# Row maximum of attention scores: two reductions and a scaled join, against two accumulating tensor-scalar passes

## The chip, the cores and the metric

The kernel runs on one core of a Trainium2 chip. The metric is the device time of one execution in microseconds (us). Five engines work side by side: TensorE (PE) multiplies matrices into the eight PSUM banks, VectorE (DVE) and ScalarE (ACT) read PSUM and write SBUF, GpSimd (POOL) works in SBUF, and SyncE (SP) issues most transfers. Each engine runs its own instructions in order, and the engines wait for each other on semaphores.

## What is computed

The reference is a transformer block: a layer norm, sixteen-head attention, and a feed-forward part with 32 routed experts and a shared one; all of it is added to the input. Only the attention matters here:

```python
scores = jnp.einsum('bqhk,bshk->bhqs', Q, K) / jnp.sqrt(d_head)
attn = jax.nn.softmax(scores, axis=-1)
out_h = jnp.einsum('bhqs,bshk->bqhk', attn, V)
```

There are 2 batches, 16 heads of width 64, and 2048 queries and keys in each batch, all in fp32. The softmax subtracts the maximum of each row before the exponential, so a row's 2048 scores must all be seen before its first exponential.

## The kernel before, in words

`project_and_route` does the norm, the projections and the routing, `run_experts` the experts, and `attend` (from L795) the attention. Only `attend` is touched. It works on tiles of 128 queries: 2 batches x 16 heads x 16 tiles make 512 tiles, and four tiles make a group, so there are 128 groups. `over_heads` (L879) runs the same list of slots on each engine; a slot holds the work of several tiles at different stages, since the stages lag behind each other.

For one tile the scores take four PSUM banks. The first 1024 keys (the early half) go to banks 0 and 1 or 4 and 5 by turns (`EARLY`, L774), the last 1024 (the late half) to banks 2 and 3 (`LATE`). The stages are:

- PE, in one slot: two transposes of an older tile (L1113), the early scores and the late scores (`score`, L1100, eight matmuls), the output projection of an older tile (`project`, L1147), and a part of an older group's product with V (`times_v`, L1132). Before the late scores PE waits for the late exponential of the tile before (L1095). At the first place of a group `times_v` waits for `oT_done`, ACT's copy of the finished product of the group before (L1124).
- DVE, in one slot (`body`, L1250): `maximum(s, 0)` reduces the early half (L1229, after `early_scored`), `maximum(s, 1)` reduces the late half (after `late_scored`) and then, after its own `max_step` semaphore has told it that both reductions are finished, joins the two maxima and scales them by -1/8 (L1234). This `neg_max` releases ACT by `max_done`. Then comes a 32x32 block transpose of the tile before (`turn_blocks`, L1246), which needs that tile's early exponential. Once in a group there is a small reciprocal (L1260).
- ACT, in one slot: the scaling of an older output (L1195), the late exponential (after `max_done`), the copy of the transposed pieces (L1171), the early exponential (both L1183, with the row sums taken by the accumulator), and once in a group the copy of the product into `oT` (L1211).
- POOL and SP move the block transposes' results (L1042, L924) and add the outputs (L1057).

The scores in PSUM are read by DVE (the reductions) and then by ACT (the exponentials, which apply the 1/8 as their `scale`); nothing writes them after PE.

Of the kernel before, what the change touches and what calls it, by code (L numbers as in the profile page):

```python
# [9 lines left out]
ALU = mybir.AluOpType  # L10
ACT = mybir.ActivationFunctionType
AX = mybir.AxisListType
# [6 lines left out]
H, DH = 16, 64  # L19
# [11 lines left out]
def wait_pos(eng, sem, value):  # L31

    if not isinstance(value, int) or value > 0:
        eng.wait_ge(sem, value)
# [760 lines left out]
def attend(nc, io, scr, keep, ahead, start):  # L795
    with ExitStack() as stack:
        m = Memory(nc, stack, "at")
        ps = m.ps("ps", [P, 8, CH])
# [12 lines left out]
        half_max = m.sb("half_max", [P, 2, 2])  # L811
        neg_max = m.sb("neg_max", [P, 2])
# [14 lines left out]
        max_step = m.sem("max_step")  # L827
        max_done = m.sem("max_done")
# [50 lines left out]
        def over_heads(eng, body):  # L879
            for b in range(B):  # L880
                for s in slots(b, 0):
                    body(b, 0, s)
                with nc.Fori(0, H // 2 - 1, engines=[eng.engine], hint_back_edge=True,
                             head_slot={eng.engine: 0}) as i:
                    for u in (1, 2):
                        for s in slots(b, (i, u)):
                            body(b, (i, u), s)
                for s in slots(b, H - 1):
                    body(b, H - 1, s)

        def exchanges(head, g):

            return (head * (GROUPS // 2) + g // 2 + 1) * (QD * (QD - 1) * 16)
# [105 lines left out]
        def row(k):  # L999

            return rows_first[:, k, :] if k < K // 2 else rows_last[:, k - K // 2, :]

        def wait_gathered(eng, n, slot, passed):

            first, end = FETCHED[slot]
            wait_apart(eng, gathered[slot // GT], n * (end - first) * 16 + (end - first) * 16, passed)
# [158 lines left out]
        @block.scalar  # L1165
        def _(act):
            def take(s):
                group, parity, j = s["turn"]
                act.wait_ge(turned, s["tile"])
                wait_pos(act, pv_done, GT * (group - 2) + 1)  # L1170
                nc.scalar.copy(turned_sb[:, parity, :, :, j, :],  # L1171
                               ps[:, TURN_BANK, 0:TURNED * P].rearrange("p (t r c) -> p t r c", r=QD, c=32)).then_inc(copied, 1)

            def exponent(s, half):
                i, tile = s["s"], s["tile"]
                wait_pos(act, blocks_done, tile - 1)
                if half == 1:
                    act.wait_ge(max_done, tile + 1)
                    wait_pos(act, turned, tile - 1)
                    banks, done = LATE, late_exp  # L1180
                else:
                    banks, done = EARLY[i % 2], early_exp
                nc.scalar.activation(prob[:, i % 2, half * 1024:(half + 1) * 1024],  # L1183
                                     ps[:, banks[0]:banks[1], :].rearrange("p b c -> p (b c)"),
                                     ACT.Exp, bias=neg_max[:, i % 2:i % 2 + 1], scale=DH ** -0.5,
                                     accum_out=half_sum[:, i % TILES, half:half + 1]).then_inc(done, 1)

            def scale_out(s):
                group, g, j, _ = s["out"]
                n, t = group * GT + j, g * GT + j  # L1190
                act.wait_ge(projected, n + 1)
                if j == 0:
                    act.wait_ge(inv_done, group + 1)
                wait_pos(act, added, n + 1 - (RING if s["s"] >= 2 else 2))
                nc.scalar.activation(scaled_sb[:, t % RING, :], ps[:, TURN_BANK, 0:D], ACT.Identity,  # L1195
                                     scale=inv[:, t:t + 1]).then_inc(scaled, 1)

            def body(b, h, s):
                if s["out"]:
                    scale_out(s)  # L1200
                if s["scores"]:
                    exponent(s, 1)
                if s["turn"]:
                    take(s)
                if s["scores"]:
                    exponent(s, 0)
                if s["pv"] and s["pv"][2] == GT - 1:
                    group, g, _ = s["pv"]
                    act.wait_ge(pv_done, GT * (group + 1))
                    wait_pos(act, projected, GT * (group - 1) + 1)  # L1210
                    nc.scalar.copy(oT[:, g % 2, :].rearrange("p (j r c) -> p r j c", r=QD, c=32),  # L1211
                                   ps[:, PV_BANK, :].rearrange("p (r j c) -> p r j c", j=GT, c=32)
                                   ).then_inc(oT_done, 1)
                if s["s"] in SCALED:
                    first, end = SCALED[s["s"]]
                    wait_gathered(act, s["head"], s["s"] - 4, act_waits)
                    for k in range(first, end):
                        nc.scalar.activation(row(k), row(k), ACT.Identity, scale=g_gain[:, k:k + 1]
                                             ).then_inc(g_scaled, 1)

            over_heads(act, body)

        @block.vector
        def _(dve):
            def maximum(s, half):
                i, tile = s["s"], s["tile"]
                dve.wait_ge(late_scored if half else early_scored, tile + 1)
                banks = LATE if half else EARLY[i % 2]
                nc.vector.tensor_reduce(half_max[:, i % 2, half:half + 1], ps[:, banks[0]:banks[1], :],  # L1229
                                        AX.XY, ALU.max).then_inc(max_step, 1)  # L1230
                if half == 1:
                    dve.wait_ge(max_step, 2 * tile + 2)
                    wait_pos(dve, early_exp, tile - 1)
                    nc.vector.tensor_scalar(neg_max[:, i % 2:i % 2 + 1], half_max[:, i % 2, 0:1],  # L1234
                                            half_max[:, i % 2, 1:2], -(DH ** -0.5), ALU.max, ALU.mult
                                            ).then_inc(max_done, 1)

            def turn_blocks(s):
                group, parity, j = s["turn"]
                g = (s["s"] - 1) // GT % GROUPS  # L1240
                back = 1 if s["s"] == 0 else 0
                dve.wait_ge(early_exp, s["tile"])
                if j == 0:
                    wait_pos(dve, exchanged[parity], exchanges(s["head"] - back, g) - QD * (QD - 1) * 16)
                    wait_pos(dve, diag_done, QD * (group - 1))
                nc.vector.transpose(blocks[:, parity, :, j, :, :].rearrange("p c t k -> p t c k"),  # L1246
                                    prob[:, (s["s"] - 1) % 2, 0:MOVED * P].rearrange("p (t c k) -> p t c k", c=QD, k=32)
                                    ).then_inc(blocks_done, 1)

            def body(b, h, s):  # L1250
                if s["scores"]:
                    maximum(s, 0)
                    maximum(s, 1)
                if s["turn"]:
                    turn_blocks(s)
                if s["pv"] and s["pv"][2] == 3:
                    group, g, _ = s["pv"]
                    tiles = slice(g * GT, (g + 1) * GT)
                    dve.wait_ge(sum_step, group + 1)
                    nc.vector.reciprocal(inv[:, tiles], total[:, tiles]).then_inc(inv_done, 1)  # L1260

            over_heads(dve, body)
# [84 lines left out]
```

## Time and profile before

| what | value |
|---|---|
| median of three runs | 3316.84 us (3316.4 to 3321.31) |
| profiled execution | 3314.84 us |
| its span, first to last instruction | 3313.2 us |
| busy in the span: PE, DVE | 3120.2 us (94%), 2627.2 us (79%) |
| busy in the span: ACT, POOL | 1966.2 us (59%), 2101.2 us (63%) |

The busy times are averages over the whole kernel. The attention runs from about 960 us to the end, and its stages have to be read from its own stretch. Matmuls overlap each other, so two starts in a row tell more than one duration.

### The profile page before, as it was taken

What the parts mean: (1) busy time and instruction counts of PE and PEld (TensorE: products, weight loads), DVE (VectorE), ACT (ScalarE), POOL (GpSimd) and SP (SyncE); (2) the same over time, 40 slices, a digit from 0 to 9 for tenths busy, and PEclk for the clock granted to TensorE, in tenths of its full rate; (3) what the DMA queues carried; (4) which work ended last, traced back from release to release, by engine and by line L of the source; (5) the groups of instructions that cost most, each with busy time, mean ns of one, the idle gap of its engine ahead of it and who ended that gap; (6) DMA issues with size and microseconds to landing.
All of it is one profiled execution on the core that took longest, in us unless ns stands there. A gap on an engine that the chain in (4) does not pass through costs nothing.

```text
span 3313.2 us, 53765 instructions
## 1 busy us (share of the span) xinstructions
PE 3120.2 (94%) x13444; PEld 1605.2 (48%) x13444; DVE 2627.2 (79%) x2773; ACT 1966.2 (59%) x3797; POOL 2101.2 (63%) x2148
## 2 busy tenths in 40 slices
PE   7976778999979999999999999999999999999997
PEld 3343323445545555555555554545555555555553
DVE  8611123433389999999999999989999999999994
ACT  4510123024357777777777776767777777777774
POOL 4877771001146777777777777667777777777776
PEclk9998889999989999999999999999999999999999
DMA  8820147776677888889888888888887989888886
GB/s 313 330 76 29 63 154 288 168 201 229 206 193 198 221 202 222 224 221 224 215 221 203 220 224 217 215 233 226 214 220 203 221 223 220 226 215 221 204 212 163
DMA packets 319011, 685.66 MB, mean 207 GB/s; under 512 B 120749, under 2 KB 170680, under 8 KB 318544
## 3 DMA queue, kind: packets, MB, share of 16 engines
q1 hardware_dynamic: 289744, 626.48, 71.8%
q0 software_dynamic: 29184, 58.22, 5.5%
q8 instruction: 34, 0.56, 0.1%
q14 instruction: 49, 0.40, 0.0%
HBM read 198.37 MB, written 159.51 MB: 108 GB/s over the span
## 4 chain that ended last, share of the span: by engine, by line
PE 64%; DVE 2%; issue 2%; DMA 1%; SPq 1%; POOL 1%; ACT 0%; POOLq 0%; ACTq 0%; DVEq 0%
PE at_ps L1100 26%; PE at_ps L1132 25%; PE at_ps L1147 8%; PE at_ps L1113 5%; DVE at_half_max L1229 1%; DMA at_moved<-at_blocks 1%; SPq L924 1%; DVE at_blocks L1246 1%; POOL at_moved L1042 0%; DMA ahead_xe<-ye,at_g_index 0%; POOL ahead_acc L1057 0%; POOL ahead_acc L1034 0%; DVE at_neg_max L1234 0%; ACT at_scaled L1195 0%; ACT at_prob L1183 0%
## 5 line engine op out<-in xcount | busy, mean ns | idle before, releaser
L1183 ACT ACTIVATE at_prob<-at_ps,at_neg_max 128x1024 f32<-128x1024 f32 x1024 | 1150.0, 1123 | 322.6 <-DVE at_neg_max L1234 286.0
L1229 DVE TENSOR_REDUCE at_half_max<-at_ps 128x1 f32<-128x1024 f32 x1024 | 1201.9, 1214 | 39.3 <-PE at_ps L1100 37.5
L1246 DVE STREAM_TRANSPOSE at_blocks<-at_prob 128x1792 f32<-128x1792 f32 x512 | 1042.9, 2037 | 10.2 <-ACT at_prob L1183 8.8
L1042 POOL COPY at_moved<-at_blocks 32x1792 f32<-32x1792 f32 x512 | 857.8, 1675 | 152.2 <-DVE at_blocks L1246 57.3
L1100 PE MATMUL at_ps<-ahead_k_hl,ahead_q_hh 128*128 128x512 f32 x2048 | 855.9, 418 | 23.7 <-ACT at_prob L1183 17.1
L1132 PE MATMUL at_ps<-at_moved,at_v 128*64 128x512 f32 x3584 | 864.3, 596 | 4.3 <-DMA at_moved<-at_blocks 4.3
L1100 PE MATMUL at_ps<-ahead_k_hl,ahead_q_ll 128*128 128x512 f32 x2048 | 810.5, 396 | 0.0
L1057 POOL TENSOR_TENSOR ahead_acc<-ahead_acc,at_scaled 128x256 f32<-128x256 f32 x512 | 376.3, 735 | 251.0 <-ACT at_scaled L1195 123.6
L1100 PEld LDWEIGHTS at_ps<-ahead_k_hl,ahead_q_hh 128*128 128x128 f32 x2048 | 389.5, 190 | 97.2 <-ACT at_prob L1183 24.3
L1132 PEld LDWEIGHTS at_ps<-at_moved,at_v 128*64 128x64 f32 x3584 | 263.6, 138 | 352.8 <-issue 298.3
L1195 ACT ACTIVATE at_scaled<-at_ps,at_inv 128x256 f32<-128x256 f32 x512 | 242.8, 474 | 318.5 <-PE at_ps L1147 269.0
L1100 PEld LDWEIGHTS at_ps<-ahead_k_hl,ahead_q_ll 128*128 128x128 f32 x2048 | 390.5, 191 | 68.4
L1147 PE MATMUL at_ps<-ahead_dn,ahead_xe 128*64 128x256 f32 x2048 | 335.8, 406 | 13.2 <-ACT at_turned_sb L1171 10.8
L289 POOL DMA_INDIRECT xbuf<-pr_ebase,pr_stage_i x256 | 250.2, 977 | 100.2 <-issue 75.7
L1113 PEld LDWEIGHTS at_ps<-keep_ident,at_prob 128*128 128x128 f32 x1024 | 104.5, 141 | 423.6 <-issue 372.2
L648 POOL DMA_DIRECT2D ye<-ahead_acc x32 | 24.2, 757 | 370.6 <-ACT ahead_acc L665 367.4
L1113 PE MATMUL at_ps<-keep_ident,at_prob 128*128 128x128 f32 x1024 | 226.0, 303 | 11.0 <-issue 11.0
L1171 ACT COPY at_turned_sb<-at_ps 128x256 f32<-128x256 f32 x512 | 186.6, 365 | 30.1 <-PE at_ps L1113 18.5
L1183 ACT ACTIVATION_READ_ACCUMULATOR at_prob<-at_ps,at_neg_max 128x1 f32 x1024 | 204.4, 200 | 0.0
L1147 PEld LDWEIGHTS at_ps<-ahead_dn,ahead_xe 128*64 128x64 f32 x2048 | 103.1, 135 | 199.7 <-issue 195.5
L1022 POOL DMA_INDIRECT ahead_gu<-ye,at_g_index x128 | 132.7, 1036 | 77.2 <-POOL at_g_gain L1018 28.1
L1022 POOL DMA_INDIRECT ahead_xe<-ye,at_g_index x128 | 131.2, 1025 | 60.6 <-issue 33.0
(112 smaller groups left out, 2601.9 us busy)
## 6 DMA issues: line engine op xcount, KB each, us to landing
at_moved<-at_blocks SPq DMA_DIRECT2D x1536, 224.0 KB
ahead_k_hl<-k_parts SPq DMA_DIRECT2D x64, 512.0 KB, 8.6
ahead_q_hh<-q_parts SPq DMA_DIRECT2D x128, 256.0 KB, 4.6
ahead_q_ll<-q_parts SPq DMA_DIRECT2D x128, 256.0 KB, 6.1
xbuf<-pr_zeros SPq DMA_DIRECT2D x32, 512.0 KB, 3.8
q_parts<-pr_part_hi SPq DMA_DIRECT2D x64, 256.0 KB
q_parts<-pr_part_lo SPq DMA_DIRECT2D x64, 256.0 KB
k_parts<-pr_part_hi SPq DMA_DIRECT2D x64, 256.0 KB
```

The costliest lines, as they stand in the source:

```text
L289: nc.gpsimd.indirect_dma_start(out=scr["xbuf"][:, :], out_offset=bass.IndirectOffsetOnAxis(ap=stage_i[:, q, k:k + 1], axis=0), in_=stage_x ...
L1022: nc.gpsimd.indirect_dma_start(out=row(k), out_offset=None, in_=scr["ye"][:, :], in_offset=bass.IndirectOffsetOnAxis(ap=g_index[:, k:k + 1 ...
L1042: nc.gpsimd.tensor_copy(moved[r * 32:(r + 1) * 32, parity, r, :, :, :], blocks[r * 32:(r + 1) * 32, parity, r, :, :, :]).then_inc(diag_don ...
L1057: nc.gpsimd.tensor_tensor(acc[:, t, :], acc[:, t, :], scaled_sb[:, t % RING, :], ALU.add).then_inc(added, 1)
L1100: last = nc.tensor.matmul(ps[:, bank, :], q[:, g % 2, j * P:(j + 1) * P], k_hl[:, side, c * CH:(c + 1) * CH], start=first, stop=not first)
L1113: last = nc.tensor.transpose(ps[:, TURN_BANK, j * P:(j + 1) * P], prob[:, s["s"] % 2, t * P:(t + 1) * P], keep["ident"][:, :])
L1132: last = nc.tensor.matmul(ps[side:side + DH, PV_BANK, :], v[:, t, :], p_T, start=(place == 0 and n < 2), stop=(place == GT - 1 and n >= le ...
L1147: last = nc.tensor.matmul(ps[side:side + DH, TURN_BANK, 0:D], oT[:, g % 2, j * P + side:j * P + side + DH], wo[:, s["out_side"], :], start ...
L1183: nc.scalar.activation(prob[:, i % 2, half * 1024:(half + 1) * 1024], ps[:, banks[0]:banks[1], :].rearrange("p b c -> p (b c)"), ACT.Exp, ...
L1195: nc.scalar.activation(scaled_sb[:, t % RING, :], ps[:, TURN_BANK, 0:D], ACT.Identity, scale=inv[:, t:t + 1]).then_inc(scaled, 1)
L1229: nc.vector.tensor_reduce(half_max[:, i % 2, half:half + 1], ps[:, banks[0]:banks[1], :], AX.XY, ALU.max).then_inc(max_step, 1)
L1246: nc.vector.transpose(blocks[:, parity, :, j, :, :].rearrange("p c t k -> p t c k"), prob[:, (s["s"] - 1) % 2, 0:MOVED * P].rearrange("p ( ...
```

## The change

In `maximum` both reductions and the small join are replaced by two tensor-scalar passes. Each reads its half of the scores, multiplies by -1/8, writes the product back in place in PSUM, and takes the minimum of the products with the accumulator. The first pass begins its minimum at 3.0e38; the second begins at the first's result, which it reads from `half_max` in SBUF, and leaves the joined minimum in `neg_max`. The minimum of the scaled negative scores is the negative of the scaled maximum, so `neg_max` holds the same number as before. The exponential takes `scale=-1.0`, since the scores now lie in PSUM scaled and negated. The wait on `max_step`, which stood ahead of the small join, stands ahead of the second pass and asks for the first pass alone.

```diff
@@ exponent
-                                     ACT.Exp, bias=neg_max[:, i % 2:i % 2 + 1], scale=DH ** -0.5,
+                                     ACT.Exp, bias=neg_max[:, i % 2:i % 2 + 1], scale=-1.0,
@@ maximum
-                nc.vector.tensor_reduce(half_max[:, i % 2, half:half + 1], ps[:, banks[0]:banks[1], :],
-                                        AX.XY, ALU.max).then_inc(max_step, 1)
-                if half == 1:
-                    dve.wait_ge(max_step, 2 * tile + 2)
+                into = ps[:, banks[0]:banks[1], :].rearrange("p b c -> p (b c)")
+                if half == 0:
+                    nc.vector.tensor_scalar(into, into, -(DH ** -0.5), 3.0e38, ALU.mult, ALU.min,
+                                            accum_out=half_max[:, i % 2, 0:1]).then_inc(max_step, 1)
+                else:
+                    dve.wait_ge(max_step, tile + 1)
                     wait_pos(dve, early_exp, tile - 1)
-                    nc.vector.tensor_scalar(neg_max[:, i % 2:i % 2 + 1], half_max[:, i % 2, 0:1],
-                                            half_max[:, i % 2, 1:2], -(DH ** -0.5), ALU.max, ALU.mult
-                                            ).then_inc(max_done, 1)
+                    nc.vector.tensor_scalar(into, into, -(DH ** -0.5), half_max[:, i % 2, 0:1], ALU.mult, ALU.min,
+                                            accum_out=neg_max[:, i % 2:i % 2 + 1]).then_inc(max_done, 1)
```

## Rows read from the trace of the kernel before

**Rows 1.** The page: busy time of the engines, and the chain that ended last, by engine and line.

```profile
PE 3120.2 (94%) x13444; PEld 1605.2 (48%) x13444; DVE 2627.2 (79%) x2773; ACT 1966.2 (59%) x3797; POOL 2101.2 (63%) x2148
...
PE 64%; DVE 2%; issue 2%; DMA 1%; SPq 1%; POOL 1%; ACT 0%; POOLq 0%; ACTq 0%; DVEq 0%
PE at_ps L1100 26%; PE at_ps L1132 25%; PE at_ps L1147 8%; PE at_ps L1113 5%; DVE at_half_max L1229 1%; DMA at_moved<-at_blocks 1%; SPq L924 1%; DVE at_blocks L1246 1%; POOL at_moved L1042 0%; DMA ahead_xe<-ye,at_g_index 0%; POOL ahead_acc L1057 0%; POOL ahead_acc L1034 0%; DVE at_neg_max L1234 0%; ACT at_scaled L1195 0%; ACT at_prob L1183 0%
```

**Rows 2.** Busy time by stretch: stretch, its length, then PE, PEld, DVE, ACT, POOL.

```profile
1200.00:1700.00 500.00, 499.60 (x2423) 259.78 (x2422) 494.53 (x469) 369.65 (x743) 369.91 (x374) 1.00 0.87 218
```

**Rows 3.** Groups by form, DVE: count, busy us, mean ns, idle before them.

```profile
L1229 DVE TENSOR_REDUCE at_half_max<-at_ps 128x1 f32<-128x1024 f32 x1024 | 1201.9, 1214 | 39.3 <-PE at_ps L1100 37.5 <-issue 0.4
L1246 DVE STREAM_TRANSPOSE at_blocks<-at_prob 128x1792 f32<-128x1792 f32 x512 | 1042.9, 2037 | 10.2 <-ACT at_prob L1183 8.8 <-DMA at_moved<-at_blocks 0.6
```

**Rows 4.** Timeline of PE, one group of four tiles: start us, duration us, instruction.

```profile
2041.59 0.44 PE L1113 MATMUL at_ps<-keep_ident,at_prob 128*128 128x128 f32 x2
2043.81 0.65 PE L1147 MATMUL at_ps<-ahead_dn,ahead_xe 128*64 128x256 f32 x4
2044.29 1.89 PE L1132 MATMUL at_ps<-at_moved,at_v 128*64 128x512 f32 x8
...
2057.36 0.65 PE L1147 MATMUL at_ps<-ahead_dn,ahead_xe 128*64 128x256 f32 x4
2057.87 1.08 PE L1132 MATMUL at_ps<-at_turned_sb,at_v 128*64 128x512 f32 x4
...
2059.74 0.44 PE L1113 MATMUL at_ps<-keep_ident,at_prob 128*128 128x128 f32 x2
```

**Rows 5.** Timeline of DVE in the same group.

```profile
2043.00 2.35 DVE L1229 TENSOR_REDUCE at_half_max<-at_ps 128x1 f32<-128x1024 f32 x2
...
2045.52 2.03 DVE L1246 STREAM_TRANSPOSE at_blocks<-at_prob 128x1792 f32<-128x1792 f32 x1
2047.52 2.36 DVE L1229 TENSOR_REDUCE at_half_max<-at_ps 128x1 f32<-128x1024 f32 x2
...
2061.15 2.35 DVE L1229 TENSOR_REDUCE at_half_max<-at_ps 128x1 f32<-128x1024 f32 x2
```

**Rows 6.** Timeline of DVE, a tile in which it catches up after a stall.

```profile
2018.26 2.04 DVE L1246 STREAM_TRANSPOSE at_blocks<-at_prob 128x1792 f32<-128x1792 f32 x1
2020.22 0.14 DVE L1260 RECIPROCAL at_inv<-at_total 128x4 f32<-128x4 f32 x1
2020.27 2.32 DVE L1229 TENSOR_REDUCE at_half_max<-at_ps 128x1 f32<-128x1024 f32 x2
2022.63 0.21 DVE L1234 TENSOR_SCALAR at_neg_max<-at_half_max 128x1 f32<-128x1 f32 x1
2022.76 2.03 DVE L1246 STREAM_TRANSPOSE at_blocks<-at_prob 128x1792 f32<-128x1792 f32 x1
```

**Rows 7.** Timeline of ACT, end of the same group: an exponential, its accumulator read, the copy.

```profile
2056.08 1.13 ACT L1183 ACTIVATE at_prob<-at_ps,at_neg_max 128x1024 f32<-128x1024 f32 x1
2057.09 0.21 ACT L1183 ACTIVATION_READ_ACCUMULATOR at_prob<-at_ps,at_neg_max 128x1 f32 x1
2057.18 0.60 ACT L1211 COPY ahead_xe<-at_ps 128x512 f32<-128x512 f32 x1
```

**Rows 8.** Waits between 1200 and 3200 us: total us, times, longest.

```profile
PEld at_ps L1132 <- ACT ahead_xe L1211: 7.5, 25, 0.3
```

**Rows 9.** Groups by form, DVE, from the other stages and the reciprocal.

```profile
L467 DVE TENSOR_TENSOR pr_part_hi<-pr_ps,pr_bv 128x512 f32<-128x512 f32 x64 | 44.0, 691 | 65.0 <-PE pr_ps L575 58.3 <-DMA v_rows<-pr_part_hi 3.7 <-DMA k_parts<-pr_part_lo 3.1
L458 DVE SCALAR_TENSOR_TENSOR pr_part_lo<-pr_ps,pr_bq,pr_part_hi 128x512 fp32r<-128x512 f32 x40 | 30.0, 750 | 84.6 <-ACT pr_part_hi L325 53.5 <-issue 31.1
...
L704 DVE TENSOR_TENSOR ex_hid<-ex_silu_g,ex_up 128x512 f32<-128x512 f32 x32 | 22.2, 693 | 5.4 <-ACT ex_silu_g L671 5.4
...
L1260 DVE RECIPROCAL at_inv<-at_total 128x4 f32<-128x4 f32 x128 | 17.3, 135 | 12.8 <-POOL at_total L1066 12.8
...
L390 DVE TENSOR_TENSOR pr_weight<-pr_score,pr_mask 128x1024 f32<-128x1024 f32 x1 | 2.2, 2175 | 0.0
```

## Prediction

> **What bounds the kernel now.** I read the page first. TensorE is busy 94% of the span and VectorE 79%, and the chain that ended last consists mostly of TensorE's score and value matmuls, with VectorE at 2% [rows 1]. That makes VectorE look harmless, but these are averages over stages. The second view, busy time by stretch, shows the attention alone: in 500 us PE is busy 499.60 us and DVE 494.53 us [rows 2]. Both are full. The groups by form show the same from DVE's side: 1024 reductions with 39.3 us of idle time before them in all, most of it waiting for PE, and 512 transposes with 10.2 us [rows 3]. So the question is which of two full engines has a little room left, and the timelines answer it.
>
> PE: from the first pair of transposes shown to the pair four tiles later there are 59.74 - 41.59 = 18.15 us [rows 4]. DVE in the same group: 61.15 - 43.00 = 18.15 us [rows 5]. Who waits for whom shows in a tile in which DVE is behind and catches up [rows 6]: from the block transpose to the next instruction it needs 20.22 - 18.26 = 1.96 us, and from the join to the transpose 22.76 - 22.63 = 0.13 us. From the first reduction to the transpose a normal tile takes 45.52 - 43.00 = 2.52 us [rows 5]. So DVE could do a tile in 2.52 + 1.96 = 4.48 us. In rows 5 its next tile begins 47.52 - 45.52 = 2.00 us after the transpose, 0.04 us later than it could: it waits for PE's early scores. The tile with the reciprocal takes 22.76 - 18.26 = 4.50 us, 0.02 more. A group thus needs 4 x 4.48 + 0.02 = 17.94 us of DVE against 18.15 us that PE sets. **The room is 0.21 us a group, about 0.05 us a tile.** PE is the bound, but only by a little over one per cent.
>
> There is a second, thinner path. At a group's first place PE starts its value product 57.87 - 57.36 = 0.51 us after the projection, against 44.29 - 43.81 = 0.48 us in another tile [rows 4], and ACT's copy that it needs ends at 57.18 + 0.60 = 57.78, just ahead of the 57.87 [rows 7]. PE's weight loads waited for this copy 25 times in 2000 us, for 7.5 us in all [rows 8]. That copy follows the two exponentials, and these follow `neg_max`; whatever delays `neg_max` delays PE there, nearly from the first hundredth.
>
> **The change, part by part.** *Removed:* two reductions, 1.214 us each by mean, whose pair takes 2.35 us, so that the second begins 2.35 - 1.21 = 1.14 us after the first [rows 3, 5]; the small join; and its wait for the second reduction. All this is the 2.52 us above, and `neg_max` is ready 2.36 + 0.21 = 2.57 us after the first reduction in the catching-up tile [rows 6], about 2.60 in a normal one, where the pair is 0.03 longer.
>
> *Added:* (a) two passes over 128x1024. Nothing in this trace takes a running minimum in a tensor-scalar pass or writes PSUM from DVE, so I bound it: the reduction reads the same elements, and the 128x512 forms cost 691 ns with a source in PSUM and 693 ns with both in SBUF [rows 9], so where an operand lies has made no difference. I take 1.14 us from the start of a pass to the next instruction. The lower end is the same, as 1024 elements have to be streamed either way; the upper end is a rival below.
>
> (b) Two accumulator reads. ACT's exponential, which also leaves a sum, is followed by a read as an instruction of its own, 0.21 us long, with the next instruction 57.18 - 57.09 = 0.09 us behind its start [rows 7]. On DVE I expect the same pair. The Trainium skill, VectorE: DVE Perf Modes, section "Two Vector instructions with no wait between them", says that an operation which writes out its accumulator is two instructions, the main one and the read; the ACT row agrees, and no row here shows it on DVE. For the length there are two neighbours: ACT's read (right kind, other engine) at 0.21, and DVE's reciprocal on four elements (right engine, other kind) at 0.135, with the next instruction 0.05 behind [rows 6, 9]. Neither is nearer, so I take the middle: 0.17 us long, 0.07 us to the next start. The ends stay for the range.
>
> (c) The wait. The second pass has to see the first's result. Before, two reductions ran into each other without a wait; now the first read has to end (0.17) and its semaphore has to pass, 0.04 us as from the reductions' end to the join (20.27 + 2.32 = 22.59 to 22.63 [rows 6]). Queued behind that wait on DVE are the second pass, the block transpose and everything after; ACT's late exponential waits for the result. The other wait, on the early exponential two tiles back, is long fulfilled and costs nothing.
>
> (d) The second pass reads its start value from SBUF. The form with such a per-partition operand takes 750 ns against 691 [rows 9]: I take 0.06; the ends are 0 (hidden) and 0.08, by which the join with its two operands, 0.21, is longer than the reciprocal [rows 6, 9].
>
> *Nothing:* the exponential's `scale` is a constant in the same instruction. POOL and SP get their blocks a little later, but PE uses these nine tiles on (`PV_LAG`). No DMA is moved.
>
> **The sum.** From the first pass to the transpose: 1.14 + 0.17 + 0.04 + 1.14 + 0.06 + 0.07 = 2.62 us instead of 2.52. A tile then takes 2.62 + 1.96 = 4.58 us, a group 4 x 4.58 + 0.02 = 18.34 us against 18.15: DVE becomes the bound by 0.19 us a group. Over 128 groups that is **24 us**. The thin path gives less: `neg_max` comes at 1.14 + 0.17 + 0.04 + 1.14 + 0.06 + 0.17 = 2.72 instead of 2.60, 0.12 us a group, and it is the same delay, not another. The profiled execution took 3314.84 us (span 3313.2 and 1.64 around it), 2 us less than the median; on the median the forecast is 3317 + 24 = **3341 us**. With ACT's price for both reads (0.21 and 0.09) the group is 18.58 us and the time 3372; with the reciprocal's (0.135 and 0.05) DVE fits into 18.15, the thin path alone costs 0.05 x 128 = 6 us (`neg_max` at 1.14 + 0.135 + 0.04 + 1.14 + 0.06 + 0.135 = 2.65), and the time is 3323. So this case's own range is 3323 to 3372.
>
> **The rivals.** *PE stays the bound (not slower).* One mechanism: the small instructions are cheap enough for DVE's 0.05 us of room. With the reciprocal's price and a hidden start value the sum is 1.14 + 0.135 + 0.04 + 1.14 + 0.05 = 2.505, no more than 2.52, `neg_max` is not later, and the time stays at 3317. It decides at 0.05 us more per tile. For it: the short reciprocal on the same engine. Against it: the 0.06 of the pointer form.
>
> *Faster.* If the read overlaps the end of the pass, `neg_max` comes earlier and the thin path's loss goes. Three tiles of a group take 4.52 (47.52 - 43.00 [rows 5]), the fourth 18.15 - 13.56 = 4.59: at most 0.07 x 128 = 9 us, so 3308. Against it: PE has no other idle time to give back [rows 2].
>
> *Writing PSUM costs.* If a pass ends later because its 1024 results go to PSUM, both halves pay. The largest difference that an operand's kind makes in rows 9 is 0.06, so 0.12 a tile: with the reciprocal's prices 4.465 + 0.12 = 4.585, a group 18.36, 27 us; with the forecast's, 4.70, 18.82, 86 us. The time is 3344 to 3403. Speaking against it, source rows show no such difference [rows 9]. The Trainium skill, Perfetto Trace Analysis, section "Optimizing Scalar/DVE Operations", puts DVE's access overhead at about 60 ns on SBUF and 125 ns on PSUM; by an estimate from these two figures two outputs moved to PSUM would add 0.13 us a tile. The source rows disagree with that, and no row shows an output there.
>
> *In place halves the rate.* Reading and writing the same bank might take turns. A 128x1024 operation that took turns is L390 at 2175 ns [rows 9], 0.96 above the reduction: 1.92 x 512 = 983 us, so about 4320. Nothing else speaks for it.
>
> That the second pass might not go on from the first's result would change numbers, not times.
>
> **How the numbers follow.** A measurement can tell about 0.2%, 6.6 us, from no change. The forecast's case gets 0.43, PE as the bound 0.30, faster 0.08, PSUM writes 0.16, the halved rate 0.03. Slower is 0.43 + 0.16 + 0.03 = 0.62, same 0.30, faster 0.08. The range runs from 3313, which holds the unchanged case, to 3395, which holds the forecast's and most of the PSUM case; left out are the halved rate, nearly all of the faster case and the top of the PSUM case, some 0.15.
>
> **What would show it.** Right: two accumulator reads a tile on DVE of 0.14 to 0.21 us; 2.57 us or more from first pass to transpose; DVE without idle time and PE waiting for ACT's exponentials; 18.2 to 18.6 us a group. Wrong: passes clearly above 1.2 us, reads under 0.1 us, or a group that is still 18.15 us with DVE waiting for PE.

## The result, and the profile after

The changed kernel takes 3340.44 us (median of 9 runs, 3337.58 to 3348.47), the kernel before 3320.47 us beside it (median of 10 runs). The medians lie 20 us apart; the ratio of the runs, which is not that of the medians, is 1.0066, 95% interval 1.0054 to 1.0078: slower by about 22 us. The forecast was 3341 us. As the experiments show, it came to that number with two of its steps wrong, which offset each other; that the two figures agree so closely is luck.

The profiled execution of the changed kernel took 3352.89 us, 12 us over its median, so its span is no measure of a change of 20 us. I compare undisturbed heads instead: from the transposes of one tile to those of the tile 16 further on, which is four groups, at PE. About two thirds of the heads in both profiles agree with the ones shown within 0.02 us. First the kernel before, then the changed one (start us, duration us, instruction):

```profile
2261.62 0.44 PE L1113 MATMUL at_ps<-keep_ident,at_prob 128*128 128x128 f32 x2
...
2334.19 0.44 PE L1113 MATMUL at_ps<-keep_ident,at_prob 128*128 128x128 f32 x2
```

```profile
2434.05 0.44 PE L1113 MATMUL at_ps<-keep_ident,at_prob 128*128 128x128 f32 x2
...
2507.32 0.44 PE L1113 MATMUL at_ps<-keep_ident,at_prob 128*128 128x128 f32 x2
```

A head goes from 72.57 to 73.27 us, a group from 18.14 to 18.32. There are 32 heads, so 0.70 x 32 = 22.4 us: the regular work of the attention is enough for the whole difference, and no rare stall is needed to explain it.

The page after, busy time of the engines and the same stretch by windows (answering to [rows 1, 2]):

```profile
PE 3142.5 (94%) x13444; PEld 1606.5 (48%) x13444; DVE 2611.8 (78%) x3285; ACT 1960.3 (58%) x3797; POOL 2097.5 (63%) x2148
```

```profile
1200.00:1700.00 500.00, 498.56 (x2401) 257.12 (x2401) 486.36 (x573) 364.89 (x736) 365.96 (x368) 1.00 0.87 216
```

VectorE has 512 instructions more and less busy time; in the 500 us it is busy 486.36 instead of 494.53, although the kernel is slower. A share of busy time would have called this a relief. The groups by form, DVE, show what the busy time is made of:

```profile
L1236 DVE TENSOR_SCALAR_CACHE_REDUCE at_ps<-at_ps,at_half_max 128x1024 f32<-128x1024 f32 x512 | 661.7, 1292 | 60.0 <-DVE at_ps L1231 5.4 <-PE at_ps L1100 3.1
L1231 DVE TENSOR_SCALAR_CACHE_REDUCE at_ps<-at_ps 128x1024 f32<-128x1024 f32 x512 | 618.8, 1209 | 39.0 <-PE at_ps L1100 36.0
L1236 DVE DVE_READ_ACCUMULATOR at_ps<-at_ps,at_half_max 128x1 f32 x512 | 72.5, 142 | 0.0
L1231 DVE DVE_READ_ACCUMULATOR at_ps<-at_ps 128x1 f32 x512 | 70.1, 137 | 5.5 <-issue 5.5
```

Each pass is followed by an accumulator read of its own. That is the rule of the Trainium skill (VectorE: DVE Perf Modes, "Two Vector instructions with no wait between them") that the prediction cited; the trace agrees. The second pass has 60.0 us of idle time before it, 0.117 us each time: nearly all of it is the wait for the first. Its timeline, DVE, a tile and a half of the head above:

```profile
2440.05 1.20 DVE L1231 TENSOR_SCALAR_CACHE_REDUCE at_ps<-at_ps 128x1024 f32<-128x1024 f32 x1
2441.16 0.13 DVE L1231 DVE_READ_ACCUMULATOR at_ps<-at_ps 128x1 f32 x1
2441.40 1.29 DVE L1236 TENSOR_SCALAR_CACHE_REDUCE at_ps<-at_ps,at_half_max 128x1024 f32<-128x1024 f32 x1
2442.61 0.14 DVE L1236 DVE_READ_ACCUMULATOR at_ps<-at_ps,at_half_max 128x1 f32 x1
2442.61 2.04 DVE L1247 STREAM_TRANSPOSE at_blocks<-at_prob 128x1792 f32<-128x1792 f32 x1
2444.58 0.14 DVE L1261 RECIPROCAL at_inv<-at_total 128x4 f32<-128x4 f32 x1
2444.63 1.20 DVE L1231 TENSOR_SCALAR_CACHE_REDUCE at_ps<-at_ps 128x1024 f32<-128x1024 f32 x1
...
2447.21 2.04 DVE L1247 STREAM_TRANSPOSE at_blocks<-at_prob 128x1792 f32<-128x1792 f32 x1
2449.22 1.23 DVE L1231 TENSOR_SCALAR_CACHE_REDUCE at_ps<-at_ps 128x1024 f32<-128x1024 f32 x1
2450.36 0.14 DVE L1231 DVE_READ_ACCUMULATOR at_ps<-at_ps 128x1 f32 x1
2450.61 1.29 DVE L1236 TENSOR_SCALAR_CACHE_REDUCE at_ps<-at_ps,at_half_max 128x1024 f32<-128x1024 f32 x1
```

Read it step by step: first pass to its read 1.11 us; read to second pass 0.24 (0.13 of read, 0.11 of hand-over); second pass to transpose 1.21; transpose to the next instruction 1.97. A tile needs 4.53 us of VectorE, where the prediction had put it at 4.48 before [rows 5, 6]. That 4.48 is a little too high: its 2.52 us come from a tile in which VectorE had just waited for PE. Behind the reciprocal it waits in neither kernel, and there first pass to transpose goes from 22.76 - 20.27 = 2.49 us [rows 6] to 2447.21 - 2444.63 = 2.58. So the change costs VectorE nearer 0.09 us a tile than 0.05. The read of the second pass and the transpose start together, at 2442.61: that read takes no place of its own in the queue. With the reciprocal's 0.05 a group needs 4 x 4.53 + 0.05 = 18.17 us. That is only 0.03 more than the 18.14 of before, and the group takes 18.32. Behind the last transpose shown VectorE even waits: the next first pass starts 2.01 us after it instead of 1.97. Where does PE stand in that group?

```profile
2438.57 0.44 PE L1113 MATMUL at_ps<-keep_ident,at_prob 128*128 128x128 f32 x2
2443.08 0.44 PE L1113 MATMUL at_ps<-keep_ident,at_prob 128*128 128x128 f32 x2
2445.30 0.65 PE L1147 MATMUL at_ps<-ahead_dn,ahead_xe 128*64 128x256 f32 x4
2445.94 1.08 PE L1132 MATMUL at_ps<-at_turned_sb,at_v 128*64 128x512 f32 x4
...
2447.80 0.44 PE L1113 MATMUL at_ps<-keep_ident,at_prob 128*128 128x128 f32 x2
2452.33 0.44 PE L1113 MATMUL at_ps<-keep_ident,at_prob 128*128 128x128 f32 x2
```

PE needs 4.51 and 4.53 us for its ordinary tiles, as before, and 4.72 for the one in which a group's product with V begins. There the product starts 0.64 us after the projection, 0.51 before [rows 4]. It waits for ACT's copy (timeline of ACT, answering to [rows 7]):

```profile
2442.79 1.12 ACT L1183 ACTIVATE at_prob<-at_ps,at_neg_max 128x1024 f32<-128x1024 f32 x1 [0.75 <-DVE at_ps L1236]
...
2444.14 1.13 ACT L1183 ACTIVATE at_prob<-at_ps,at_neg_max 128x1024 f32<-128x1024 f32 x1
...
2445.24 0.59 ACT L1211 COPY ahead_xe<-at_ps 128x512 f32<-128x512 f32 x1
```

The maximum is ready at 2442.75; the late exponential starts at 2442.79, the early one at 2444.14, the copy ends at 2445.83, and PE goes on at 2445.94. So PE's three other tiles run ahead of VectorE, which falls back by 0.02 us in each, and once in a group PE stands at this copy until VectorE's lateness has come through. The waits between 1200 and 3200 us say the same (answering to [rows 8]):

```profile
PEld at_ps L1132 <- ACT ahead_xe L1211: 11.9, 25, 0.5
...
PEld at_ps L1100 <- ACT at_prob L1183: 3.4, 2, 3.0
```

The weight loads wait 11.9 us for the copy, 7.5 before, and the loads for the scores wait for the exponentials only twice. This is the thin path of the prediction; the theory under test I call the ring, as it closes over PE's next scores, for which VectorE then waits.

### The profile page after: what moved, and what is told of

It is laid out like the page before. It is cut to its first block and busy times, and to the rows that moved or that the text cites. A ratio compares the mean times of both kernels' runs of the same rounds, so it can differ in the third digit from the quotient of the medians.

```text
span 3351.2 us, 53859 instructions
## 1 busy us (share of the span) xinstructions
PE 3142.5 (94%) x13444; PEld 1606.5 (48%) x13444; DVE 2611.8 (78%) x3285; ACT 1960.3 (58%) x3797; POOL 2097.5 (63%) x2148
## 5 line engine op out<-in xcount | busy, mean ns | idle before, releaser
L1236 DVE TENSOR_SCALAR_CACHE_REDUCE at_ps<-at_ps,at_half_max 128x1024 f32<-128x1024 f32 x512 | 661.7, 1292 | 60.0 <-DVE at_ps L1231 5.4
L1231 DVE TENSOR_SCALAR_CACHE_REDUCE at_ps<-at_ps 128x1024 f32<-128x1024 f32 x512 | 618.8, 1209 | 39.0 <-PE at_ps L1100 36.0
```

Of the source, the lines that this page charges most:

```text
L1231: nc.vector.tensor_scalar(into, into, -(DH ** -0.5), 3.0e38, ALU.mult, ALU.min, accum_out=half_max[:, i % 2, 0:1]).then_inc(max_step, 1)
L1236: nc.vector.tensor_scalar(into, into, -(DH ** -0.5), half_max[:, i % 2, 0:1], ALU.mult, ALU.min, accum_out=neg_max[:, i % 2:i % 2 + 1]).th ...
```

## The experiments

The kernel before took 3361 and 3364 us (medians) on the two chips of these runs, some 40 us more than on the first, so ratios to the kernel before on the same chip are compared, and heads. Four kernels ran together on one chip, four on another.

**1. ACT's copy ahead of the early exponential, in the changed kernel.** The `if s["pv"]` block with the copy to `oT` in ACT's `body` moves up:

```diff
                 if s["turn"]:
                     take(s)
+                if s["pv"] and s["pv"][2] == GT - 1:
+                    ...
-                if s["scores"]:
-                    exponent(s, 0)
-                if s["pv"] and s["pv"][2] == GT - 1:
-                    ...
+                if s["scores"]:
+                    exponent(s, 0)
```

> The changed kernel, with ACT's copy of the finished product (once in a group) issued ahead of the early exponential instead of behind it. In the changed kernel's profile three of a group's four tiles take PE 4.52 us and the fourth, in which PE waits for this copy, 4.77; VectorE needs 4.53 a tile, 4 x 4.53 + 0.05 = 18.17 a group, but the group takes 18.32. Theory ring (the delay runs from the maximum over ACT's exponentials and that copy into PE's fourth tile, and back to VectorE with the next scores): the copy comes over a microsecond earlier, PE no longer waits, and the group falls to VectorE's own 18.17 to 18.22: 0.10 to 0.15 x 128 = 13 to 19 us less than the changed kernel, 3321 to 3327. Theory VectorE alone (it is full by itself, as the prediction put it): the group stays at 18.32 and the time at 3340.

Ratio 1.0027 (1.0016 to 1.0038). A head at PE, and the same tile as above:

```profile
2605.05 0.44 PE L1113 MATMUL at_ps<-keep_ident,at_prob 128*128 128x128 f32 x2
...
2616.34 0.65 PE L1147 MATMUL at_ps<-ahead_dn,ahead_xe 128*64 128x256 f32 x4
2616.83 1.03 PE L1132 MATMUL at_ps<-at_turned_sb,at_v 128*64 128x512 f32 x4
...
2677.93 0.44 PE L1113 MATMUL at_ps<-keep_ident,at_prob 128*128 128x128 f32 x2
```

PE's product starts 0.49 us after the projection: the wait is gone. A head takes 72.88 us, 18.22 a group, just above the 18.17 reckoned for VectorE. In the changed kernel the wait at the copy therefore costs 73.27 - 72.88 = 0.39 us a head, as the ring says. The other 0.31 us over the kernel before are VectorE, which is now the bound: its first pass follows the transpose after 1.96 or 1.97 us in nearly every tile without a reciprocal, and PE waits for the late exponential in tile after tile (waits between 1200 and 3200 us):

```profile
PEld at_ps L1100 <- ACT at_prob L1183: 80.3, 387, 2.8
```

**2. The same move in the kernel before.**

> The kernel before, with the same move of the copy. Theory ring: PE's wait of 0.03 us once in a group goes, the group falls from 18.14 to 18.10 at the least, at most 5 us: a ratio of 0.998 to 1.000. Theory VectorE alone: no difference at all, ratio 1.000.

Ratio 0.9981 (0.9973 to 0.9990):

```profile
2520.90 0.44 PE L1113 MATMUL at_ps<-keep_ident,at_prob 128*128 128x128 f32 x2
...
2593.17 0.44 PE L1113 MATMUL at_ps<-keep_ident,at_prob 128*128 128x128 f32 x2
```

A head falls from 72.57 to 72.27 us, a group to 18.07. The gain, 0.30 x 32 = 10 us by the heads and some 6 by the ratio, is more than the 5 us that I had allowed: the wait at the copy cost more in the kernel before than the 0.03 us between projection and product. Experiments 1 and 2 have to be read together. With the copy moved in both kernels the change still costs 72.88 - 72.27 = 0.61 of its 0.70 us a head. Of the 0.39 us that the copy costs in the changed kernel, 0.30 had been paid before the change already, and only 0.09 are new.

**3. The products into SBUF instead of PSUM.**

```diff
+        spill = m.sb("spill", [P, 2, 2 * CH], BF16)
-  scale=-1.0,
+  scale=DH ** -0.5,
-  nc.vector.tensor_scalar(into, into, -(DH ** -0.5), 3.0e38, ...
+  nc.vector.tensor_scalar(spill[:, 0, :], into, -(DH ** -0.5), 3.0e38, ...
-  nc.vector.tensor_scalar(into, into, -(DH ** -0.5), half_max[:, i % 2, 0:1], ...
+  nc.vector.tensor_scalar(spill[:, 1, :], into, -(DH ** -0.5), half_max[:, i % 2, 0:1], ...
```

> The changed kernel, but both passes write their products to a scratch tile in SBUF (bf16, used by nobody), and the exponential reads the unscaled scores with its old scale of 1/8. Both theories above say that PSUM as the place of the result costs nothing: passes of 1.21 and 1.29 us, a group of 18.32, 3340 us within 5. Theory PSUM write: the second pass falls from 1.29 to 1.21 us or both fall below 1.2, and the time falls by 0.08 x 512 = 41 us or as far as PE allows, to 3320.

Ratio 1.0009 (1.0000 to 1.0018). Groups by form, DVE:

```profile
L1237 DVE TENSOR_SCALAR_CACHE_REDUCE at_spill<-at_ps,at_half_max 128x1024 bf16<-128x1024 f32 x512 | 657.4, 1284 | 60.6 <-DVE at_spill L1232 5.4 <-PE at_ps L1101 3.2 <-issue 0.4
L1232 DVE TENSOR_SCALAR_CACHE_REDUCE at_spill<-at_ps 128x1024 bf16<-128x1024 f32 x512 | 622.3, 1215 | 36.8 <-PE at_ps L1101 33.8
...
L1237 DVE DVE_READ_ACCUMULATOR at_spill<-at_ps,at_half_max 128x1 f32 x512 | 42.5, 83 | 0.0
L1232 DVE DVE_READ_ACCUMULATOR at_spill<-at_ps 128x1 f32 x512 | 42.5, 83 | 5.3 <-issue 5.3
```

None of the theories had this. The passes are as long as before, 1284 and 1215 ns, so the place of the results costs them nothing, as the first two said. But the time falls, because the accumulator reads fall from 142 and 137 to 83 ns. The first read lies ahead of the second pass and both lie ahead of the maximum. A head takes 2597.91 - 2525.20 = 72.71 us, 18.18 a group. The claim that PSUM as the place of the result costs nothing falls.

**4. No start value and no wait.** The second pass starts from a constant:

```diff
-                    dve.wait_ge(max_step, tile + 1)
-  nc.vector.tensor_scalar(into, into, -(DH ** -0.5), half_max[:, i % 2, 0:1], ...
+  nc.vector.tensor_scalar(into, into, -(DH ** -0.5) / 16, 3.0e38, ...
```

(the first pass has the factor / 16 too). The kernel leaves out the first half's maximum, so it shows times and is no version to use.

> The changed kernel with a second pass that starts from a constant and does not wait for the first, so that the maximum is taken over the second half alone; its factor is 1/128 in place of 1/8, so that the exponentials stay finite. If the wait for the first accumulator read (0.24 us) and the operand read from SBUF (0.09 us) are the whole price of the change, the first pass to the transpose falls from 2.57 to 2.24 to 2.30 us, the maximum is ready after 2.40 instead of 2.71, PE is the bound again and the group takes 18.10 to 18.14: 3313 to 3320 us, both for theory ring and theory VectorE alone. If the accumulator reads themselves or the passes cost VectorE time, first pass to transpose stays above 2.4 us.

Ratio 0.9977 (0.9965 to 0.9989), faster than the kernel before. Timeline of DVE:

```profile
2473.61 0.14 DVE L1231 DVE_READ_ACCUMULATOR at_ps<-at_ps 128x1 f32 x1
2473.61 1.26 DVE L1235 TENSOR_SCALAR_CACHE_REDUCE at_ps<-at_ps 128x1024 f32<-128x1024 f32 x1
2474.79 0.14 DVE L1235 DVE_READ_ACCUMULATOR at_ps<-at_ps 128x1 f32 x1
2474.79 2.04 DVE L1246 STREAM_TRANSPOSE at_blocks<-at_prob 128x1792 f32<-128x1792 f32 x1
2476.97 1.23 DVE L1231 TENSOR_SCALAR_CACHE_REDUCE at_ps<-at_ps 128x1024 f32<-128x1024 f32 x1
2478.12 0.14 DVE L1231 DVE_READ_ACCUMULATOR at_ps<-at_ps 128x1 f32 x1
2478.12 1.27 DVE L1235 TENSOR_SCALAR_CACHE_REDUCE at_ps<-at_ps 128x1024 f32<-128x1024 f32 x1
```

Nothing waits for a read here, and both reads start together with what follows them. First pass to second 1.15 us, second to transpose 2474.79 - 2473.61 = 1.18, together 2.33: less than the 2.52 of before. From the transpose to the next first pass there are now 2476.97 - 2474.79 = 2.18 us, 0.21 more than VectorE needs: it waits for PE's scores. So neither the passes nor the reads are dear. A head takes 72.30 us; PE is the bound.

**5. A start value from SBUF, no wait.** As 4, with the start value `keep["ident"][:, 0:1]`.

> The changed kernel with a second pass that starts from a per-partition value in SBUF which nobody writes at that time (a column of the identity matrix) and does not wait for the first; its factor is 1/128 in place of 1/8. Between the kernel without seed and wait (1.15 us from the first pass to the second, 1.18 from the second to the transpose) and the changed kernel (1.12 + 0.24 = 1.36 and 1.21) this shows the seed without the wait. If the seed costs 0.06 (the row of the pointer form), first pass to transpose is 2.33 + 0.06 = 2.39 us and the wait alone is worth 2.57 - 2.39 = 0.18; if the seed's read hides, it is 2.33 to 2.36. In both cases PE is the bound, a group of 18.07 us and a ratio of 0.997 to 0.999 to the kernel before.

Ratio 0.9975 (0.9962 to 0.9989); a head takes 72.33 us (transposes at 2449.98 and 2522.31). From second pass to transpose, DVE:

```profile
2470.61 1.29 DVE L1235 TENSOR_SCALAR_CACHE_REDUCE at_ps<-at_ps,keep_ident 128x1024 f32<-128x1024 f32 x1
...
2471.81 2.04 DVE L1246 STREAM_TRANSPOSE at_blocks<-at_prob 128x1792 f32<-128x1792 f32 x1
```

1.20 us instead of 1.18: the start value costs 0.02, not 0.06. What is left of the 2.56 us of the changed kernel, 2.56 - 1.15 - 1.20 = 0.21, is the wait for the first read. It is 0.24 like for like: the 1.15 comes from passes before which VectorE had waited for scores, and behind such a wait the changed kernel takes 2450.61 - 2449.22 = 1.39 us from first pass to second.

**6. The changed kernel again**, on the chip of 5, 7 and 8.

> The changed kernel once more, unaltered, on the chip that the other kernels run on, so that ratios can be compared. Every theory: a group of 18.32 us and a ratio of 1.0066 within 0.0015 to the kernel before.

Ratio 1.0054 (1.0040 to 1.0067), with its accumulator reads and its groups as in the first profile. The change is the same on another chip, within the intervals.

**7. Only the first product into SBUF, in fp32.**

```diff
+        spill = m.sb("spill", [P, 2 * CH])
-  scale=-1.0,
+  scale=-1.0 if half else DH ** -0.5,
-  nc.vector.tensor_scalar(into, into, -(DH ** -0.5), 3.0e38, ...
+  nc.vector.tensor_scalar(spill[:, :], into, -(DH ** -0.5), 3.0e38, ...
```

> The changed kernel with the first pass alone writing its products to a scratch tile in SBUF, in fp32; the early exponential reads the unscaled scores with a scale of 1/8, the second pass stays in place. It asks why both accumulator reads fell from 0.136 to 0.083 us where the products went to SBUF in bf16. If the memory is the reason (a read behind a pass into PSUM ends later): first read 0.083, second still 0.14, first read to second pass 0.19 in place of 0.24, a group of 18.18 to 18.25, a ratio of 1.001 to 1.004. If the type is the reason: first read 0.136, group 18.32, ratio 1.0066.

Ratio 1.0033 (1.0021 to 1.0045). Groups by form, DVE:

```profile
L1237 DVE DVE_READ_ACCUMULATOR at_ps<-at_ps,at_half_max 128x1 f32 x512 | 72.6, 142 | 0.0
...
L1232 DVE DVE_READ_ACCUMULATOR at_spill<-at_ps 128x1 f32 x512 | 42.3, 83 | 4.8 <-issue 4.8
```

In one kernel the read behind the pass into SBUF takes 83 ns and the one behind the pass into PSUM 142. It is where the products go, not their type. Whether PSUM itself is the reason, or that the pass writes back to the place it reads, stays open: no run writes the products to another place in PSUM. A head takes 2467.03 - 2394.11 = 72.92 us, 18.23 a group.

**8. Steps 1 and 3 together.**

> Products of both passes to SBUF (bf16) and ACT's copy of the finished product ahead of the early exponential: the two single steps that took the group from 18.32 to 18.18 and to 18.20. Theory ring: with both, VectorE needs 1.12 + 0.19 + 1.21 + 1.96 = 4.48 a tile and 17.97 a group, less than PE's 18.07, so that PE alone is left: a group of 18.07, the same as the kernel before with the copy moved, ratio 0.998. If the steps only replaced one wait by another, the group stays at 18.18 and the ratio at 1.001 or above.

Ratio 0.9969 (0.9958 to 0.9981):

```profile
2446.62 0.44 PE L1114 MATMUL at_ps<-keep_ident,at_prob 128*128 128x128 f32 x2
...
2518.89 0.44 PE L1114 MATMUL at_ps<-keep_ident,at_prob 128*128 128x128 f32 x2
```

72.27 us a head, exactly that of experiment 2, and 72.71 - 72.27 = 0.44 less than in experiment 3, where the copy stood in its old place. With VectorE's 4.48 us a tile and the copy out of the way PE alone is left, and in that state the form by which the maximum is taken makes no difference. This version beats both kernels, and so does experiment 2; whether 8 beats 2 is not settled, since they ran on different chips and their heads are equal.

## Why the prediction came out as it did

*That the kernel would be slower by some 24 us* came true: 22 us by the heads, 0.66% by the ratio. *That VectorE has 0.05 us of room in a tile* fits the runs too, but by luck, since both numbers behind it were too high. PE's own pace is not 18.15 but 18.07 us a group (experiments 2 and 8), as the copy's wait was in the 18.15; and with the 2.49 of rows 6 VectorE needs 4 x (2.49 + 1.96) + 0.05 = 17.85, not 17.94.

*The sum of one tile* was 2.62 us and measured 2.56. Its terms were off on both sides. The passes (1.14) and the kind of the reads (0.17; 0.137 and 0.142) were about right. The hand-over was 0.11 instead of 0.04. The second read was given 0.07 of VectorE's queue and took nothing (experiment 4 shows it for both). The start value was given 0.06 and took 0.02.

*The step that failed* is this one: "The thin path gives less [...] and it is the same delay, not another." The prediction took the larger of two needs, VectorE's sum and the 18.15 of before, and let the thin path vanish in it. The group is longer than either: VectorE alone takes 18.22 us (experiment 1), PE alone 18.07, and the changed kernel 18.32. The wait at the copy comes on top, with 0.10 us in the changed kernel and 18.14 - 18.07 = 0.07 in the kernel before. Of the 0.18 us that the change costs a group, 18.22 - 18.07 = 0.15 is VectorE's need above PE's pace, and 0.03 the growth of the wait. PE cannot keep the time that it gains in three tiles, because it must meet VectorE's work, through ACT, at one fixed place in the group. By the measured tile alone, 18.17, VectorE would have added 0.03 us to the 18.14, 4 us in all. The term that was too large in the tile (4 x 0.05 = 0.20 us a group) and what the sum left out (18.32 - 18.17 = 0.15, of which the wait at the copy is 0.10) nearly offset each other: that is how the forecast came to 3341.

*Of its signs of being right* the reads came, 0.137 and 0.142 us, and the 18.32 us a group. First pass to transpose came at 2.56 to 2.61 us in most tiles, at the edge. The maximum's lateness was forecast at 2.72 us after the first pass and measured 2442.75 - 2440.05 = 2.70. PE waiting for ACT's exponentials did not come: in the changed kernel it waits for the copy, and VectorE has some idle time. Such a wait in tile after tile shows only in experiment 1, where the copy is out of the way.

*Of the rivals*, the one on PSUM writes was right about the direction and wrong about the place: not the passes end later but the accumulator reads behind them, 0.054 and 0.059 us longer. The Trainium skill's figures for VectorE's access overhead on SBUF and PSUM (Perfetto Trace Analysis, "Optimizing Scalar/DVE Operations") led to an estimate of 0.13 us a tile in the passes; the measured passes disagree, 1209 and 1215 ns, and two reads make 0.11 of the maximum's latency. The rival that PE would stay the bound needed 0.05 us a tile less, and experiments 3 to 5 show how near it was: a cheaper read brings most of the loss back, and leaving out the wait brings back all of it. The savings end at PE's own 72.27 us a head: experiments 1 and 3 save 0.39 and 0.56 alone and 1.00 together (experiment 8), and leaving out the wait (0.97) comes to nearly the same. The rival on the faster side had the size of the thin path's loss right, 0.07 us a group, but only moving the copy gives it back; the change does not. Halved rate and a pass that does not go on from the first's result were not seen; the halved rate's own sum makes 3317 + 983 = 4300, not 4320.

## What to carry to other kernels

When two engines are full to within one per cent, compare not only their sums over a period but every fixed place where one must meet the other, and ask what the result that you delay releases there. In these runs an accumulator output was cheap as long as nothing waited for it (experiment 4); where the next pass on the same engine waited, the read, the hand-over and the place of the main output all came onto the path. Before making the work on a full engine cheaper, see whether an instruction off the path, as ACT's copy here, can be issued earlier: that move of a few lines gave 0.39 us a head in the changed kernel and 0.30 in the kernel before. And try such a move in both kernels before you count its gain as part of what the change had cost.

## What the hardware showed that I had not expected

VectorE's accumulator read takes 83 ns behind a pass whose output goes to SBUF and 137 to 142 ns behind one that writes back in place in PSUM, with passes of nearly equal length (1215 and 1209 ns for the first). It starts at the same time as the next instruction of the queue when that does not need it (2473.61 in experiment 4). From its end to the start of a pass that waits for it 0.11 us go by, against 0.04 us from the two reductions to the join in the kernel before [rows 6].
